# Rotating q straight from PSUM in a decoder block with attention and routed experts

### Which function is being tuned?

```python
q = (h @ w_qc @ w_qup).reshape(b, t, H, D).transpose(0, 2, 1, 3)
q = _rms(_rope(q, cos, sin), q_norm_w)
...
sws = jnp.einsum('bhtd,bsd->bhts', q, sw_k) / np.sqrt(D)
p_full = softmax(concatenate([where(mask, sws, -inf), sink], -1), -1)
attn = sparse_out + einsum('bhts,bsd->bhtd', p_full[..., :t], sw_v)
...
x = _layernorm(x + attn_out)
x = _layernorm(x + x * decayed_scan(ctx * ctx))
x = _layernorm(x + moe(x))

def _rope(x, cos, sin):            # RD = 64
    xr, xp = x[..., :RD], x[..., RD:]
    x1, x2 = xr[..., :RD // 2], xr[..., RD // 2:]
    return concatenate([x1 * cos - x2 * sin, x2 * cos + x1 * sin, xp], -1)
```

### Which lines change?

VectorE's three products of the rotation read q from `ps_q` and wait for the projection. GpSimd's sum, now the first writer of the rotated half of `qs`, waits for the transposes of two units before. ScalarE copies only the elements from 64 on, in one instruction per unit, after the rotation of that unit; it stands behind the evacuation of the transposed q and in front of the squares. TensorE's waits count one copy per unit, and its transposes wait for it. `ln_b` stands right behind the rotation in VectorE's list.

```diff
--- before.py
+++ after.py
@@ -485,13 +485,12 @@
 
 
             def evac_q(u):
-                for c in range(2):
-                    act.wait_ge(s_q_mm, 2 * u + c + 1)
-                    if u >= 2:
-                        act.wait_ge(s_qT_t, 2 * (u - 1))
-                    nc.scalar.copy(qs[:, u % 2, 4 * c:4 * c + 4],
-                                   ps_q[:, c * 512:(c + 1) * 512].rearrange("p (h d) -> p h d", d=D)) \
-                        .then_inc(s_qs, 1)
+
+                act.wait_ge(s_rope, u + 1)
+                if u >= 2:
+                    act.wait_ge(s_qT_t, 2 * (u - 1))
+                nc.scalar.copy(qs[:, u % 2, :, ROT:], ps_q[:].rearrange("p (h d) -> p h d", d=D)[:, :, ROT:]) \
+                    .then_inc(s_qs, 1)
 
             def square_q(u):
                 if u >= 2:
@@ -599,14 +598,14 @@
             for n in range(UNITS):
                 if n == 4:
                     evac_r(3)
-                if 0 < n < UNITS - 1:
-                    evac_q(n + 1)
                 if n == 1:
                     evac_r(1)
                 if n >= LAG:
                     evac_pT(n - LAG)
                 if n:
                     evac_qT(n)
+                if 0 < n < UNITS - 1:
+                    evac_q(n + 1)
                 if n + 1 < UNITS:
                     square_q(n + 1)
                 if n >= 1:
@@ -810,7 +809,7 @@
                 pe.wait_ge(s_wqup_hi, hf + 1)
                 pe.wait_ge((s_wqup_lo0, s_wqup_lo1)[hf], 1)
                 if u >= 1:
-                    pe.wait_ge(s_qs, 2 * u)
+                    pe.wait_ge(s_qs, u)
                     pe.wait_ge(s_q_ss, HALF * u)
                 else:
                     pe.wait_ge(s_qc_hi, 1)
@@ -822,6 +821,7 @@
 
             def q_turn(u):
                 pe.wait_ge(s_rot, u + 1)
+                pe.wait_ge(s_qs, u + 1)
                 if u % 2 == 1:
                     pe.wait_ge(s_vg_tok, u // 2 + 1)
                 if u >= 1:
@@ -979,7 +979,7 @@
                 if n == 2:
                     block_step(3)
                 if n == UNITS - 1:
-                    pe.wait_ge(s_qs, 2 * UNITS)
+                    pe.wait_ge(s_qs, UNITS)
                     pe.wait_ge(s_q_ss, UNITS * HALF)
                     places(0, ps_q[:, CHUNK:])
                 scores(n)
@@ -1192,6 +1192,8 @@
 
             def rot(u):
                 pool.wait_ge(s_rope, u + 1)
+                if u >= 2:
+                    pool.wait_ge(s_qT_t, 2 * (u - 1))
                 nc.gpsimd.tensor_tensor(qs[:, u % 2, :, 0:ROT], q_a[:, u % 2], q_b[:, u % 2], ALU.add) \
                     .then_inc(s_rot, 1)
 
@@ -1370,10 +1372,10 @@
             h = ROT // 2
 
             def rope(u):
-                dve.wait_ge(s_qs, 2 * (u + 1))
+                dve.wait_ge(s_q_mm, 2 * (u + 1))
                 if u >= 2:
                     dve.wait_ge(s_rot, u - 1)
-                q = qs[:, u % 2]
+                q = ps_q[:].rearrange("p (h d) -> p h d", d=D)
                 tt(q_a[:, u % 2], q[:, :, 0:ROT], bc(cos_sb[:].unsqueeze(1), [P, HALF, ROT]), ALU.mult)
                 tt(q_b[:, u % 2, :, 0:h], q[:, :, h:ROT], bc(sin_sb[:, 0:h].unsqueeze(1), [P, HALF, h]), ALU.mult)
                 tt(q_b[:, u % 2, :, h:ROT], q[:, :, 0:h], bc(sin_sb[:, h:ROT].unsqueeze(1), [P, HALF, h]),
@@ -1583,6 +1585,10 @@
                     block_copy(2, skvT[:], ps_o[:, 0:BATCH], s_skv)
                 if n + 1 < UNITS:
                     rope(n + 1)
+                if n >= 4 and n % 2 == 0:
+                    if n == 4:
+                        dve.wait_ge(s_r1, 4)
+                    ln_b((n - 4) // 2)
                 if n == 0:
                     scan(0)
                 if n == 2:
@@ -1601,10 +1607,6 @@
                 if n == 14:
                     route_b(0)
                     route_halves(0)
-                if n >= 4 and n % 2 == 0:
-                    if n == 4:
-                        dve.wait_ge(s_r1, 4)
-                    ln_b((n - 4) // 2)
                 if n in (4, 5, 6):
                     (k_norm, k_rope, k_weight)[n - 4](1)
                 scale(n)
```

### What does the profiler show before the change?

One profiled execution on the slowest core, in us unless ns is written; L12 is line 12 of the kernel. 1 busy time (PEld: TensorE's weight loads), 2 busy tenths in 40 slices (PEclk: granted clock), 3 DMA queues, 4 the chain that ended last, 5 costly groups with the idle time before them and its releaser, 6 DMA issues.

```text
span 273.5 us, 6098 instructions
## 1 busy us (share of the span) xinstructions
PE 235.0 (86%) x1909; PEld 191.3 (70%) x1925; DVE 175.0 (64%) x408; ACT 165.1 (60%) x544; POOL 168.8 (62%) x187
## 2 busy tenths in 40 slices
PE   6999669797898878689965899999899999999950
PEld 2657456676677766578764687788699999998940
DVE  0357977849999797679688983687333333323781
ACT  2489875989788968688755433332355555552124
POOL 8384867787899697978966986570044444442044
PEclk9999999999999999999999999999999999999995
DMA  6980301208599976556059299323423433113704
GB/s 202 388 297 4 77 0 32 48 15 230 165 239 287 275 202 174 160 147 151 0 115 251 70 244 304 111 82 88 136 85 119 122 120 101 59 58 106 261 17 137
DMA packets 59438, 38.81 MB, mean 142 GB/s; under 512 B 35888, under 2 KB 55088, under 8 KB 59408
## 3 DMA queue, kind: packets, MB, share of 16 engines
q1 hardware_dynamic: 38928, 23.30, 29.8%
q10 hardware_dynamic: 18608, 9.89, 12.3%
q0 software_dynamic: 1872, 5.25, 5.4%
HBM read 18.05 MB, written 16.18 MB: 125 GB/s over the span
## 4 chain that ended last, share of the span: by engine, by line
PE 45%; DVE 18%; POOL 15%; ACT 12%; issue 6%; DMA 3%; ACTq 0%; SPq 0%; POOLq 0%; DVEq 0%
ACT junk L503 5%; PE ps_s L1031 5%; PE ps_p L1078 4%; PE ps_o L1078 3%; PE ps_q L1057 3%; PE ps_q L1058 3%; PE ps_q L1059 3%; PE ps_q L729 3%; ACT xT_sb L512 3%; DMA xT_sb<-xT_in 3%; PE ps_q L731 2%; PE ps_q L730 2%; DVE l_sb L1421 2%; POOL s_sb L1210 2%; POOL s_ex L1203 2%
## 5 line engine op out<-in xcount | busy, mean ns | idle before, releaser
L1261 POOL DMA_INDIRECT picked<-ye,xg x23 | 22.0, 958 | 42.8 <-ACT ye L668 42.5
L503 ACT ACTIVATE junk<-ps_q 128x128 f32<-128x128 f32 x128 | 33.8, 329 | 0.0
L503 ACT ACTIVATION_READ_ACCUMULATOR junk<-ps_q 128x1 f32 x128 | 31.9, 260 | 0.0
L1157 POOL TENSOR_TENSOR q_r<-q_r,nhalf 128x8 f32<-128x8 f32 x16 | 27.9, 1741 | 1.3
L1195 POOL TENSOR_TENSOR qs<-q_a,q_b 128x512 f32<-128x512 f32 x16 | 22.3, 1394 | 10.0 <-DVE q_b L1379 10.0
L492 ACT COPY qs<-ps_q 128x512 f32<-128x512 f32 x32 | 18.4, 593 | 12.5 <-PE ps_q L731 11.1
L1651 DVE TENSOR_TENSOR xg_lo<-ps_t,xg_hi 128x256 fp32r<-128x256 f32 x23 | 9.8, 424 | 24.4 <-ACT xg_hi L647 24.4
L1031 PE MATMUL ps_s<-sw_dn,s_sb 128*128 128x256 f32 (+1 forms) x96 | 24.3, 385 | 0.5 <-DVE s_sb L1640 0.3
L1210 POOL TENSOR_TENSOR s_sb<-s_ex,l_sb 128x512 f32<-128x512 f32 x16 | 18.4, 1149 | 9.4 <-DVE l_sb L1423 9.2
L1254 POOL DMA_INDIRECT slots<-x2x,row x16 | 17.5, 1096 | 9.4 <-DVE row L1518 5.5
L639 ACT ACTIVATE act_g<-ps_q 128x256 f32<-128x256 f32 (+3 forms) x18 | 8.2, 457 | 23.7 <-PE ps_q L731 23.7
(11 more groups left out here) (245 smaller groups left out, 719.4 us busy)
## 6 DMA issues: line engine op xcount, KB each, us to landing
slots<-pad ACTq DMA_DIRECT2D x8, 1024.0 KB, 4.9
vg<-vg_tok SPq DMA_DIRECT2D x32, 128.0 KB, 2.9
xg<-slots SPq DMA_DIRECT2D x23, 136.0 KB, 2.1
yy<-picked SPq DMA_DIRECT2D x4, 512.0 KB, 5.4
sw_raw<-wffn_in SPq DMA_DIRECT2D x6, 256.0 KB, 4.8
e_raw<-wffn_in SPq DMA_DIRECT2D x16, 88.0 KB
xT_sb<-xT_in SPq DMA_DIRECT2D x2, 512.0 KB, 5.7
w_raws<-w_qup_in SPq DMA_DIRECT2D x2, 512.0 KB, 8.2
```

Source lines behind the costliest of these rows:

```text
L503: nc.scalar.activation(junk[:, c % 2], ps_q[:, h * D:(h + 1) * D], ACT.Square, accum_out=q_ss[:, u % 2, h:h + 1]).then_inc(s_q_ss, 1)
L1157: return nc.gpsimd.tensor_tensor(dst, dst, nhalf[0:rows, 0:dst.shape[-1]], ALU.pow)
L1261: nc.gpsimd.indirect_dma_start(out=picked, out_offset=bass.IndirectOffsetOnAxis(ap=xg[:, i % XB, HID:HID + 1].bitcast(U32), axis=0), in_=y ...
```

### How long did it take before?

| what | value |
|---|---|
| time, median of 3 runs | 276.14 us (275.79 to 277.43) |
| the profiled execution: its own time, its span | 276.0 us, 273.5 us |
| PE / DVE / ACT / POOL busy over the span | 235.0 / 175.0 / 165.1 / 168.8 us |
| busy in 80 to 100 us: PE / DVE / ACT / POOL | 17.02 / 17.85 / 16.28 / 17.21 us |
| granted TensorE clock, 12 to 160 us | 1.00 |
| ScalarE's copies of `ps_q` to `qs`, 128x512 each | 32, mean 593 ns |
| the 128x256 multiply of the rotation with nothing beside it, at 17.07 us | 0.42 us |
| scaling `s_raw<-ps_s,q_r` on DVE at 99.36 us, beside a GpSimd multiply at 99.12 us of 1.22 us | 0.68 us |

### Faster or slower?

Run time went up by 4.4%.

The changed kernel takes 288.38 us (median of 4 runs, 287.71 to 289.04) against 276.32 us before (median of 4 runs): the ratio is 1.044, with a 95% interval of 1.041 to 1.048. The profiled execution took 288.17 us with a span of 286.4 us.

A forecast was written before the change was run, and what follows sets the result against it. No engine was taken as full; waits set the attention stage's time, and the copy's wait for the rotation closes a loop. A pair takes 16.0 us, 1.45 more; about six pairs add 9 us, giving 285 us, range 277 to 292.

The forecast's parts named there:

- The odd unit: Attention stage, odd units: 3.6 us of VectorE before rotation, 1.35 rotation, 0.1, and 3.2 of ScalarE make 8.3 us.
- The rotation's length: VectorE's rotation in the attention stage: reading PSUM should shorten it, taken as 1.35 us.
- The even unit: Attention stage, even units: qT evacuations, ending 4.5 us after sums begin, come last; with ScalarE's 3.2 us, 7.7 us.
- The sum over the pairs: Attention stage, about six pairs: 1.45 us more usually, some 3 with second keys half, nothing with slots; 9 us in all.
- The gain of the moved norm: Attention stage, if rotation precedes ScalarE's copy: shorter rotation and moved norm save some 1 us a pair, about 270 us; faster 0.13.

### Why the forecast of a slowdown was right, and which of its terms were off

**The main cause.** The change makes ScalarE's copy wait for VectorE's rotation. The squares stand behind the copy in ScalarE's list, the exponential of an earlier unit stands behind the squares, and VectorE's sums, scaling and next rotation stand behind the exponential. Each engine works through its list in order, so a loop closes: sums, scaling, rotation, copy, squares, exponential, sums. The sums, one per unit of 128 tokens and 8 heads, mark the pace: an odd unit (from an odd-numbered sums to the next) takes 8.2 us round this loop, and the pair of units from the eighth sums to the tenth, which took 14.55 us, takes 17.01 us. Adding nothing but the wait of the squares for the rotation to the kernel before made it 295.5 us against 276.5; taking nothing but the dependence out of the changed kernel, by letting the rotation read another tile, brought it from 288.4 to 278.9 us.

**The wait could not simply be left out.** The rotation and the copy read the same banks of `ps_q`. The Trainium skill, "PSUM — Partial Sum Buffer", section "PSUM bank collisions raise a hardware error", says that two engines may not access one bank in the same group of 32 partitions at the same time, and counts a ScalarE read with a VectorE read among the collisions. No run here shows that; it is why the copy and the squares, which also read `ps_q`, had to be ordered against the rotation once it read PSUM. From `qs` in SBUF the rotation could run beside the squares.

**The odd unit: right.** It was put at 8.3 us, from 3.6 us of VectorE before the rotation, 1.35 us of rotation and 3.2 us of ScalarE. The trace has 8.19 us from the seventh sums to the eighth, with 95.38 - 91.78 = 3.60 before the rotation, 1.37 for it up to the copy, and 3.2 from there to the next sums at 99.97.

**The rotation's length: right.** 1.35 us were taken for the three products from PSUM. They took 1.37 us and were not lengthened by GpSimd.

**The even unit: right only where nothing else came between.** It was put at 7.7 us, with the evacuations of the transposed q (qT) ending 4.5 us after the sums begin. The unit from the twelfth to the thirteenth sums is like that: its evacuations end 139.19 - 134.68 = 4.51 us after the sums begin, and it took 142.31 - 134.68 = 7.63 us. The unit from the eighth to the ninth took 108.79 - 99.97 = 8.82 us. The timeline of the changed kernel (start us, us, engine, line, operation):

```profile
99.35 2.38 ACTq L557 DMA_DIRECT2D slots<-pad_to  x1
...
101.77 0.37 ACT L562 COPY ctx_sb<-ps_p 128x256 f32<-128x256 f32 x1 [1.83 <-issue]
...
102.31 1.03 ACT L545 COPY vg_tok<-ps_t 128x1024 f32<-128x1024 f32 x1
...
103.59 1.46 PE L834 MATMUL ps_t<-tab_sb,qs 128*128 128x128 f32 x8 [0.46 <-ACT vg_tok L545]
...
105.08 0.59 ACT L511 COPY xT_sb<-ps_t 128x512 f32<-128x512 f32 x1 [0.24 <-PE ps_t L834]
...
105.56 0.59 ACT L492 COPY qs<-ps_q 128x512 f32<-128x512 f32 x1
```

ScalarE issued a transfer in 2.38 us there, where the same issue took 0.60 us in the six other units that have it, and sat idle 1.83 us until it could evacuate. TensorE can transpose q only after `vg_tok` has left the same PSUM tile, so all of it came late: the copy starts at 105.56, 5.6 us after the sums at 99.97, though the rotation was done at 103.8. The kernel before evacuates `vg_tok` in the same place, but there, in its even unit, that began 0.56 us after the sums began, and here 2.34 us after. This made the pair 17.0 instead of 16.0 us. Why the issue took so long is open.

**The sum over the pairs: near by luck, and the count of units too small.** 9 us were summed over six pairs: 1.45 us for a usual pair, some 3 us for the one with the second half of the keys, nothing for the one in which GpSimd numbers the slots. From the fourth sums to the last, six pairs, the loss is indeed 9.2 us, but in pairs it is 3.9, 1.8, 2.5, 1.3, 0.9 and -1.3 us. The fourth of these is the one with the slots, in which the chain of waits runs mostly through GpSimd; no run tells the reasons of the single pairs apart. Another 3.5 us of loss had arisen by the fourth sums: the early units have little or no layer norm, but the same loop, and they were not counted. So the loss is 12.1 us by the medians, and the forecast of 285 us was 3.4 us short, within its range.

**The gain of the moved norm: not found in the old kernel.** It was said that the kernel would be about 270 us if the rotation were done before ScalarE needed it, through the shorter rotation and the moved norm. With the norm moved alone in the kernel before, it is 275.7 us against 276.5. There a second loop of nearly the same length takes over: GpSimd norms the probabilities, TensorE transposes them, ScalarE evacuates, squares and takes the exponential, VectorE sums, and GpSimd norms again. It took 7.27 and 7.14 us in two units that follow one another, where the kernel before took 14.55 us for a pair. So the moved norm alone does not bring the 270 us; the shorter rotation with the new wait taken out was not run. In the new loop the norm's place does count: put back there, some 0.6 us a pair.

**The clock: not in the forecast.** In two stretches of the changed kernel the granted TensorE clock is 0.57, which is time at 1.2 GHz and some at 2.4 GHz; before, it was 1.00 from 12 to 160 us. Stretches of the changed kernel (columns: us, busy us and count of PE, PEld, DVE, ACT, POOL, granted clock, DMA share, GB/s):

```profile
100.00:104.00 4.00, 2.25 (x14) 1.48 (x13) 3.73 (x8) 2.05 (x4) 2.85 (x3) 1.00 0.90 268
104.00:108.00 4.00, 3.53 (x54) 3.12 (x53) 0.49 (x2) 3.51 (x19) 3.11 (x5) 0.57 0.65 136
124.00:128.00 4.00, 1.63 (x6) 1.05 (x6) 2.49 (x5) 0.69 (x2) 3.83 (x5) 1.00 0.58 193
128.00:132.00 4.00, 3.88 (x31) 3.49 (x31) 3.86 (x10) 2.20 (x5) 3.83 (x5) 0.57 0.37 90
```

They follow stretches in which TensorE was busy for 2.25 and 1.63 of 4 us and waited for the other engines the rest of the time. The eight transposes at 103.59 us took 1.46 us, where eight took 1.04 us before, and they lie on the chain: 0.4 us. The odd unit that holds 128 to 132 us took 9.24 us instead of 8.19. By these two units the clock is some 1.5 of the 12.1 us at most, an estimate; it was not measured apart. The four runs of the changed kernel had a mean granted clock of 0.959 to 0.979 and took 289.0 to 287.7 us.

### What carries over to other kernels?

In a software pipeline over in-order engines, ask of each new wait what stands behind it in the waiting engine's list, and follow that until it comes back to the engine waited for; the length of that round is the new floor of the pace, however much busy time the change saves. Here the copy in SBUF had let VectorE's rotation run beside ScalarE's squares, and reading PSUM instead put them one behind the other: 0.6 us of ScalarE saved per unit cost a wait that made a pair of units 2.5 us longer. Measure each term in the unit it is meant for, as odd and even units have different lists, and before counting a gain look for the loop that is second longest. A chain of waits that stays on one engine does not show that this engine is full: look for the short waits in it and for what ended them.

### What did the runs show of the hardware that was not expected?

The clock fell in the middle of a busy stage, after stretches in which TensorE waited for part of the time. With the second norm put back in the changed kernel, TensorE was busy for 2.67 of the 4 us from 56 us, the granted clock was 0.55 and 0.60 in that stretch and the next, and matmuls that follow one another every 0.23 us came every 0.43 us; the unit took 2.7 us more. With nothing but the wait added to the kernel before, the clock was 0.74 and 0.50 in the same two stretches, with TensorE busy for 1.30 us of the first. With the norm moved alone in the kernel before, it fell to 0.63 and 0.61 in two stretches. The Trainium skill, "TensorE: Matmul & The Clock Gate", section "What's actually happening", says that the clock is set by how busy TensorE has been of late; the traces agree in that the falls come with stretches of waiting. But not every such stretch brought one: in the changed kernel TensorE was busy for only 1.82 us from 72 to 76 us, and the clock stayed at 1.00.

The time that ScalarE took to issue the same kind of transfer varied. In the changed kernel it was 0.60 us six times and 2.38 us once, and in the kernel before 0.60 to 0.64 us six times and 1.52 us once. During the one of 2.38 us ScalarE sat idle for 1.83 us.
